# Attention weights by one ScalarE exponential in place of a tanh quotient and a power of two

## The edit

`octaves` and `tangents` (ACT), `scale_down` and `weights` (DVE) are taken out, with their buffers and semaphores. In the place of `octaves` in ACT's loop stands `exponentials`, which writes `p` itself. The log weights, the denominators and all other work stay. Table loads are not written in the kernel; they are placed ahead of the functions that need them when it is built.

```diff
-                def octaves(n):
+                def exponentials(n):
...
                     act.wait_ge(logp_ready, G + 1)
-                    need(act, rden_ready, G)
-                    act.activation(kM[:, 0:w], lp[:, 0:w], ACT.Copy, bias=MAGIC, scale=LOG2E).then_inc(kmag_ready, 1)
...
-                    act.activation(th[:, 0:w], rem[:, 0:w], ACT.Tanh, scale=0.5).then_inc(tanh_ready, 1)
+                    if G >= 2:
+                        act.wait_ge(v_ready, PARTS * TG * (G - 1))
+                        act.wait_ge(before_ready, TG * (G - 1) + 1)
+                        act.wait_ge(den_ready, G - 1)
+                    act.activation(pw[G % 2][:, 0:w], lp[:, 0:w], ACT.Exp).then_inc(p_ready, 1)
...
                     whole_turns(n + 2, 1)
                     cosines(n + 1, 1)
-                    octaves(n)
+                    exponentials(n)
                     silu(n - 1)
                     spread(n - 4)
...
                     whole_turns(n + 2, 2)
                     high(n)
-                    tangents(n)
                     copy_memory(n + 6)
...
-                def scale_down(n):
...
-                    v.tensor_scalar(k2[:, 0:w], kM[:, 0:w], -MAGIC, None, ALU.add).then_inc(scale_done, 1)
-                    v.scalar_tensor_tensor(rem[:, 0:w], k2[:, 0:w], -LN2_HI, lp[:, 0:w], ALU.mult, ALU.add).then_inc(rem_ready, 1)
-                    v.tensor_scalar(kM[:, 0:w], k2[:, 0:w], -127.0, 127.0, ALU.max, ALU.add).then_inc(scale_done, 1)
-                    v.scalar_tensor_tensor(rem[:, 0:w], k2[:, 0:w], -LN2_LO, rem[:, 0:w], ALU.mult, ALU.add).then_inc(rem_ready, 1)
-                    v.tensor_scalar(pow2[:, 0:w], kM[:, 0:w], 8388608.0, None, ALU.mult).then_inc(scale_done, 1)
...
-                def weights(ch, n):
...
-                    ch.link(v.tensor_scalar(kM[:, 0:w], th[:, 0:w], -1.0, 1.0, ALU.mult, ALU.add))
-                    ch.link(v.reciprocal(inv[:, 0:w], kM[:, 0:w]))
-                    ch.link(v.scalar_tensor_tensor(k2[:, 0:w], th[:, 0:w], 1.0, inv[:, 0:w], ALU.add, ALU.mult))
-                    v.tensor_tensor(pw[G % 2][:, 0:w], k2[:, 0:w], pow2[:, 0:w].bitcast(F32), ALU.mult).then_inc(p_ready, 1)
...
                     total(n, 1)
-                    scale_down(n)
...
                     total(n, 3)
-                    weights(ch, n)
                     denominators(n)
```

More of the change, by code:

```diff
@@ L1337, in attention @@
         yT = sb(c, "at_yT", [P, CB * GN])
-        lp, rem, inv, pow2 = (sb(c, "at_" + n, [P, GW], I32 if n == "pow2" else F32) for n in ("lp", "rem", "inv", "pow2"))
+        lp = sb(c, "at_lp", [P, GW])
         pw, before, rden = ring("p", 2, GW), ring("before", 2, GW), ring("rden", 2, GW)
@@ L1350, in attention @@
         psA, psE, psW, psV = ps("A"), ps("E"), ps("W"), ps("V")
-        kM, k2, th, den = (psE[:, i * GW:(i + 1) * GW] for i in range(4))
+        kM, den = (psE[:, i * GW:(i + 1) * GW] for i in range(2))
         consts, pads = s("consts"), s("pads")
@@ L1361, in attention @@
         out_ready, x_added = s("out_ready"), s("x_added")
-        score_done, clipped, logp_ready, kmag_ready, rem_ready, tanh_ready = s("score_done"), s("clipped"), s("logp_ready"), s("kmag_ready"), s("rem_ready"), s("tanh_ready")
-        scale_done, p_ready, first_ready, before_ready = s("scale_done"), s("p_ready"), s("first_ready"), s("before_ready")
+        score_done, clipped, logp_ready = s("score_done"), s("clipped"), s("logp_ready")
+        p_ready, first_ready, before_ready = s("p_ready"), s("first_ready"), s("before_ready")
         den_ready, den_floor, rden_ready = s("den_ready"), s("den_floor"), s("rden_ready")
@@ L1718, in log_weights @@
                     v.tensor_tensor(lp[:, 0:w], kM[:, 0:w], ltw[:, TG * G * K:TG * G * K + w], ALU.add).then_inc(logp_ready, 1)
-                def scale_down(n):
[L1722 to L1726, removed]
-                    v.tensor_scalar(k2[:, 0:w], kM[:, 0:w], -MAGIC, None, ALU.add).then_inc(scale_done, 1)
-                    v.wait_ge(scale_done, 3 * G + 1)
-                    v.scalar_tensor_tensor(rem[:, 0:w], k2[:, 0:w], -LN2_HI, lp[:, 0:w], ALU.mult, ALU.add).then_inc(rem_ready, 1)
-                    v.tensor_scalar(kM[:, 0:w], k2[:, 0:w], -127.0, 127.0, ALU.max, ALU.add).then_inc(scale_done, 1)
-                    v.wait_ge(rem_ready, 2 * G + 1)
-                    v.scalar_tensor_tensor(rem[:, 0:w], k2[:, 0:w], -LN2_LO, rem[:, 0:w], ALU.mult, ALU.add).then_inc(rem_ready, 1)
-                    v.wait_ge(scale_done, 3 * G + 2)
-                    v.tensor_scalar(pow2[:, 0:w], kM[:, 0:w], 8388608.0, None, ALU.mult).then_inc(scale_done, 1)
-                def weights(ch, n):
[L1738 to L1742, removed]
-                    ch.link(v.tensor_scalar(kM[:, 0:w], th[:, 0:w], -1.0, 1.0, ALU.mult, ALU.add))
-                    ch.link(v.reciprocal(inv[:, 0:w], kM[:, 0:w]))
-                    ch.link(v.scalar_tensor_tensor(k2[:, 0:w], th[:, 0:w], 1.0, inv[:, 0:w], ALU.add, ALU.mult))
[L1746 to L1750, removed]
-                    v.tensor_tensor(pw[G % 2][:, 0:w], k2[:, 0:w], pow2[:, 0:w].bitcast(F32), ALU.mult).then_inc(p_ready, 1)
                 def denominators(n):
```

## What the kernel has to compute

```python
log_p = jnp.clip(score_scale[None, None, :, None] * s_raw, -20.0, 20.0)
p_w = jnp.exp(log_p + log_tw)              # 4096 tokens x 32 heads
phi = k_val[..., None] * theta
re_k, im_k = jnp.cos(phi), jnp.sin(phi)
den = jnp.cumsum(p_w[..., 0], axis=1)
num_re = jnp.cumsum(pwb * re_k, axis=1)    # pwb = p_w
num_im = jnp.cumsum(pwb * im_k, axis=1)
...                                        # num / den, times the queries
y = jax.nn.silu((y_re + y_im).reshape(b, l, DIM_K))
```

## Where the time went without the edit

| | before |
|---|---|
| median of 3 runs | 1232.9 us |
| lowest, highest | 1230.46, 1234.17 us |
| profiled execution | 1230.91 us |
| its span | 1229.2 us |
| busy PE, DVE, ACT, POOL | 1012.1, 913.7, 735.0, 759.6 us |

### Its profile

How to read it: one execution, slowest core, us unless ns; L and a number is a source line. 1 busy time by engine, 2 the same in 40 slices (tenths; PEclk the granted TensorE clock), 3 DMA queues, 4 the chain that set the end, 5 groups by cost and what they waited for, 6 DMA issues and landing times. The chain is left out here.

```text
span 1229.2 us, 20682 instructions
## 1 busy us (share of the span) xinstructions
PE 1012.1 (82%) x5784; PEld 802.2 (65%) x5784; DVE 913.7 (74%) x1774; ACT 735.0 (60%) x1318; POOL 759.6 (62%) x656
## 2 busy tenths in 40 slices
PE   0889969999735799999999989987588997999971
PEld 0678769999624565555665656643267886999960
DVE  6548855776591499999999989999754786666565
ACT  1355534655642778887877878778234554555562
POOL 2556513555562598888979788988244650555565
PEclk9899978999977999999999999999768997999996
DMA  5622254453450000000000000000061224444266
GB/s 174 247 78 87 87 182 131 137 147 105 148 160 3 3 2 4 2 5 2 4 2 4 2 4 2 2 2 2 6 252 66 92 75 113 146 139 139 96 209 227
DMA packets 80890, 101.09 MB, mean 82 GB/s; under 512 B 17680, under 2 KB 69136, under 8 KB 80656
## 3 DMA queue, kind: packets, MB, share of 16 engines
q1 hardware_dynamic: 66880, 63.94, 17.6%
q0 software_dynamic: 13056, 35.80, 7.8%
q10 hardware_dynamic: 848, 0.04, 0.0%
HBM read 54.30 MB, written 44.45 MB: 80 GB/s over the span
## 5 line engine op out<-in xcount | busy, mean ns | idle before, releaser
L1808 POOL TENSOR_TENSOR at_feat<-at_feat,at_p 128x1024 f32<-128x1024 f32 x132 | 251.2, 1908 | 50.4 <-DVE at_p L1751 31.6
L1400 PE MATMUL at_psS<-at_feat,at_tri 128*128 128x512 f32 x528 | 250.0, 597 | 10.6 <-DVE at_prod L1670 8.8
L1670 DVE TENSOR_TENSOR at_prod<-at_psS,at_qs 128x1024 f32<-128x1024 f32 x132 | 160.0, 1212 | 13.9 <-PE at_psS L1400 13.5
L1686 DVE TENSOR_REDUCE at_y<-at_prod 128x64 f32<-128x1024 f32 x132 | 159.4, 1208 | 0.2
L1400 PEld LDWEIGHTS at_psS<-at_feat,at_tri 128*128 128x128 f32 x528 | 94.1, 190 | 86.2 <-issue 83.3
L1818 POOL TENSOR_TENSOR at_turns<-at_kvs,theta_turns 128x1024 f32<-128x1024 f32 x66 | 130.7, 1981 | 9.2 <-ACT at_kvs L1557 9.2
L1188 POOL DMA_INDIRECT slots_y<-f1wide,f1index x72 | 69.2, 961 | 98.1 <-DVE f1index L961 45.2
L1425 PE MATMUL at_psW<-wchi,at_xh 128*128 128x288 f32 x264 | 98.6, 373 | 35.3 <-ACT at_qs L1519 32.7
L1188 POOL DMA_INDIRECT slots_y<-f2wide,f2index x72 | 69.8, 970 | 90.6 <-ACT f2wide L757 51.6
L1180 POOL DMA_INDIRECT slots_x<-f2wide,f2slot x64 | 65.8, 1028 | 59.2 <-DVE f2slot L902 26.3
L1526 ACT ACTIVATE at_psA<-at_turns 128x512 f32<-128x512 f32 x132 | 78.8, 597 | 39.1 <-DVE at_turns L1678 39.1
(11 more groups left out here) (414 smaller groups left out, 2958.3 us busy)
## 6 DMA issues: line engine op xcount, KB each, us to landing
f1wide<-slots_x SPq DMA_DIRECT2D x72, 129.0 KB
f2wide<-slots_x SPq DMA_DIRECT2D x72, 129.0 KB
x_all<-in_x SPq DMA_DIRECT2D x8, 512.0 KB, 9.1
expert_raw<-in_w1t SPq DMA_DIRECT2D x8, 512.0 KB, 6.5
expert_raw<-in_w2t SPq DMA_DIRECT2D x8, 512.0 KB, 9.5
f1y_low<-slots_y SPq DMA_DIRECT2D x16, 256.0 KB, 3.5
f1wide<-slots_y SPq DMA_DIRECT2D x16, 256.0 KB, 3.8
f2y_low<-slots_y SPq DMA_DIRECT2D x16, 256.0 KB, 4.0
```

The costliest lines, as they stand in the source:

```text
L1400: ins = pe.matmul(psS[j % 2][:, i * GN:(i + 1) * GN], tri1[:, :], feat[n % 2][:, j * PCOLS + i * GN:j * PCOLS + (i + 1) * GN], start=True, ...
L1670: v.tensor_tensor(shape(prod[j][:, :]), shape(psS[j % 2][:, :]), q.unsqueeze(2).to_broadcast([P, 2, REP, HM]), ALU.mult).then_inc(prod_don ...
L1686: v.tensor_reduce(y[n % 2][:, j * HM:(j + 1) * HM], prod[j][:, :].rearrange("p (c g m) -> p g c m", c=2, m=M), AX.XY, ALU.add).then_inc(su ...
L1808: g.tensor_tensor(f, f, w, ALU.mult).then_inc(v_ready, 1)
```

## Measured

New time over old: 0.9932, so faster.

| | before | changed |
|---|---|---|
| median, 6 runs each | 1230.97 us | 1223.96 us |
| lowest, highest | 1229.08, 1234.17 us | 1219.57, 1228.18 us |
| profiled execution, its span | 1230.91, 1229.2 us | 1223.32, 1221.6 us |
| busy DVE, ACT | 913.7, 735.0 us | 894.6, 751.4 us |

The changed kernel takes 0.9932 of the time, with a 95% interval of 0.9909 to 0.9956: 7 us less.

A forecast was written before the change was run, and what follows sets the result against it. The prediction took DVE to bound the attention: 3.0 us a group removed, less 0.5 us of stall and 0.5 us lost to POOL and PE, left about 2 us, 16 us over eight groups: 1217 us, range 1207 to 1230 (8 in 10).

The forecast's parts named there:

- DVE sets the pace: In the attention, DVE was taken as the pacing engine, busy 50.5 of 54 us in one group of four tiles.
- about 2 us a group remain, over the eight groups 16 us: Net gain forecast for the attention's steady part after stalls and losses, giving 1217 us.
- DVE's work as 3.0 us a group, 27 us in all: Work removed from DVE in the attention: scaling 1.13 us and weights 1.85 us per group, over nine groups.
- Two table loads of 1.28 us and their stall: Loads added to ACT per group, 2.6 us, between two whole turns; DVE waits at the next fraction, 0.5 us stall.
- The rival, that each load also empties ScalarE's pipeline for over a microsecond: ACT would pace the weights' turn, delayed 5 us or more; net 0.6 us a group lost, 1238 us; slower 0.06.
- with 4 to 6 us of slack in a group: POOL and PE in the attention have only this slack per group, so 0.5 us more is lost to them.

## Looking back

### Why the prediction was right in its range and wrong in its reason

The prediction gave 1217 us with a range of 1207 to 1230 us; the kernel took 1224.0 us. The direction held and the size was half: 14 us forecast against the 1231.0 us of before, 7.0 us measured. That the time fell into the range is partly luck: the forecast put the whole gain into the steady part, where almost none came, and nothing into the filling and draining, where most of it came.

**The main cause of the small gain.** In the steady part a turn is as long as a closed loop between TensorE and ScalarE. TensorE can't start its memory projection until ScalarE has copied the queries out of `psW`, the one buffer that both projections write; in 56.5 us of the changed kernel this was TensorE's only wait for another engine, four times, 3.9 us. ScalarE can't reach its next copy of the queries until TensorE has made that projection, or the transposes right behind it (waits of 1.7 and 2.2 us). VectorE's removed work is in neither leg; it touched the loop only by a wait of 0.17 us in one turn of four. So the four-tile group went from 56.7 to 56.5 us. With the old VectorE work put back as dummy work beside the exponential it was 56.6 us. With ScalarE's copy of the queries moved ahead of its last cosines, and nothing else, the kernel before fell from 1230.4 to 1214.7 us.

**The step that failed: "DVE sets the pace".** It was read from busy time, 50.5 of 54 us in one group, and from a turn in which DVE ran without a gap. But the pace is a matter of the whole group: it lasts 56.7 us, and over 56.5 us of the steady part DVE was busy for 53.1 us. Its heavy turn of 15.5 us (the first products of three turns started at 680.16, 695.69 and 708.64 us) was followed by one of 12.95 us, in which DVE caught up with sums that already lay ready. From the timeline of DVE of the kernel before:

```profile
680.16 1.21 DVE L1670 TENSOR_TENSOR at_prod<-at_psS,at_qs 128x1024 f32<-128x1024 f32 x1
...
708.64 1.16 DVE L1670 TENSOR_TENSOR at_prod<-at_psS,at_qs 128x1024 f32<-128x1024 f32 x1
```

A stretch without gaps can show an engine working off a backlog, and doesn't yet show that it sets the pace. From this step followed the term "about 2 us a group remain, over the eight groups 16 us"; in the steady part it measured 0.2 us a group.

**DVE's work as 3.0 us a group, 27 us in all.** Nearly a third of it did not come: DVE's busy time fell from 53.1 to 50.9 us in 56.5 us, and by 19 us over the kernel. Part of the difference is likely lost in overlaps, since an instruction that follows another at once starts 0.08 us before the other's end, and one that waits does not. What was misjudged more is its worth. It counted mostly while the pipeline fills and drains, outside the steady loop; with the work put back, 5.5 of the 7.8 us that the attention had gained were lost again.

**Two table loads of 1.28 us and their stall.** The durations were right: eight loads ahead of the exponentials and nine ahead of a silu, each 1283 ns. The forecast was 0.5 us of stall a group; a group gained 0.2 us when the loads were left out (56.5 to 56.2 us, the turn of the weights from 13.42 to 13.19 us). The reason given was that the loads hold back ScalarE's next whole turn, for which VectorE waits. It did not hold. The whole turn did come 2.0 us later, as forecast (8.5 us behind the copy of the queries, 6.45 us before). But VectorE's fraction (686.38 us) followed its product without a wait for it, and the wait ahead of that product, 0.49 us, was for TensorE's sums. The loads are cheap because ScalarE stood idle there before, 0.72 us and 1.65 us, on the stretch in which TensorE makes its projection. They have used that room up: ScalarE was busy for 11.1 of 13.6 us in this turn before and has no gap in its 13.4 us now. With one of the loads between the copy of the memory projection and that of the queries, the turn took 1.2 us more still and the kernel 1232.7 us.

**The rival, that each load also empties ScalarE's pipeline for over a microsecond (1238 us).** It did not come. The cosines ahead of the first load end at 682.00, the load starts at 682.02, and the exponential at 683.31; the second load starts at 683.64 and silu at 684.93. Both loads and the exponential together take 2.93 us. The Trainium skill, "ScalarE: Activation LUTs", section "What ACT_TABLE_LOAD costs", gives 1283 ns for a load and about 1380 ns for a drain with it. The trace agrees with the first figure and shows no gap for the second: between the end of one activation and the start of the next there are 1.31 and 1.31 us.

**POOL and PE "with 4 to 6 us of slack in a group", 0.5 us lost to them.** POOL's wait for `p`, up to 5.5 us, did vanish, and POOL waits for the features instead: its idle time ahead of them was 50.4 us before and 48.2 us after. This is what an engine off the loop does: it is early, and waits elsewhere. The prediction saw PE's busy share and not PE's wait for ScalarE, 12.5 us in twelve turns of the kernel before.

The same gap in each turn on an engine that is nearly full was the sign to follow. The Trainium skill, "Perfetto Trace Analysis", section "Optimization Strategy", says that a gap repeating over a stretch, on the engine that should be saturated, can mean too little SBUF or PSUM for the next tile. The trace agrees: the gap of 0.7 to 1.2 us stands ahead of the first write of a single PSUM buffer that two projections share. A second buffer was not tried; releasing this one earlier cut the wait from 12.5 to 2.6 us in the same stretch.

### What to carry to other kernels

Before you price work taken from the busiest engine, measure the period of the loop by the starts of one instruction that comes once a turn, and compare it with that engine's busy time over the same turns. Here VectorE had 3.4 us left in 56.5 us, so the work in its heavy turn was caught up in the next, and taking it away brought little. Look for the gap that returns in every turn on any engine, and follow it round: if it closes on itself through a single buffer, the instructions between the wait and the release are the ones that cost, and all others, table loads too, are nearly free where the engine waits anyway, until that wait is used up.

### What the runs showed of the hardware that was not expected

The number of table loads depends on what comes behind the exponential. Ahead of the silu, two a group are enough, since the sines then run on the table that was loaded for the silu. With the exponential ahead of the sines there were three a group: one for the exponential, one for the sines and one for the silu of the next turn (at 691.02, 695.28 and 703.81 us), so the table loaded for the sines didn't serve the silu.

Two whole loads, 2.57 us, cost 0.23 us a group where ScalarE had been idle; with one load of 1.28 us moved onto the loop the turn was 1.2 us longer still, 1.4 us longer than without loads. The price of a load is that of its place.
